# One attention kernel: scores of four row groups on four tiles of the array, and value sums of both row halves in one matmul

## What was changed

- Scores: a round takes the heads of four groups of 32 rows of `qT` and `kT` in turn, where a unit took those of one; 4 rounds of 64 matmuls replace 8 units of 32. A round fills both PSUM banks that were two buffers. One instruction on VectorE, GpSimd and ScalarE handles 768 columns where 384 were handled; the copy `Sm` and the maxima `mx` have one buffer, the probabilities two of twice the size.
- Value sums: the stationary operand has 49 columns on all 128 rows. Rows 0 to 47 hold the values of one head in columns 0 to 16, rows 64 to 111 those of another in columns 32 to 48, and the rest is zero; one matmul takes both row halves of the transposed probabilities. There are 128 such matmuls per group in place of 256.
- The zeros and ones of the value tiles are written before the loop.
- The embedding weights and the patch buffers lie in parts of `XNT` that are written late, which makes room for the larger tiles.
- The orders of the pieces in the queues of all engines are new. TensorE's begins with both halves of the embedding and scores 0. VectorE's turns the outputs of `s - 1` before it takes the first projection. Counts of semaphores follow.

The diff, cut to its core:

```diff
 KX = 768 // P
 UNITS = 8
 SLOTS = 8
+VW = 32 + D + 1
 SCALE = float(2 * E) ** -0.5
 MASKED = -3.0e38
 LN_EPS = 1e-5
...
         wq16 = sb("wq16", [P, 2, KT, QKV], F16)
         wo_sb = sb("wo_sb", [P, KT, E])
         wf_sb = sb("wf_sb", [P, KT, E])
-        tw_sb = sb("tw_sb", [P, KX, E])
+        tw_sb = XNT[:, ST - 4:ST - 2, :].rearrange("p s f -> p (s f)").rearrange("p (k e) -> p k e", k=KX)
         bq_sb = sb("bq_sb", [P, QKV])
         bo_sb = sb("bo_sb", [P, E])
         posb = sb("posb", [P, E])
...
         small = sb("small", [P, 48])
         half = small[:, 27:30]
 
-        xp = [sb(f"xp{i}", [P, KX, P]) for i in range(2)]
+        xp = [XNT[:, ST - 2 + i, :].rearrange("p (k m) -> p k m", k=KX) for i in range(2)]
         emb = [sb(f"emb{i}", [P, E]) for i in range(2)]
         st1 = sb("st1", [P, R, 6])
         mv1 = sb("mv1", [P, R, 2])
...
         kp = [sb(f"kp{i}", [P, J, 32]) for i in range(2)]
         qT = [sb(f"qT{i}", [P, 32 * S // 2]) for i in range(2)]
         kT = [sb(f"kT{i}", [P, 32 * S]) for i in range(2)]
-        vT = [sb(f"vT{i}", [P, 64, D + 1]) for i in range(2)]
-
-        Sm = [sb(f"Sm{i}", [P, SLOTS, S]) for i in range(2)]
-        mx = [sb(f"mx{i}", [P, SLOTS]) for i in range(2)]
-        Pr = [sb(f"Pr{i}", [P, SLOTS, SP2]) for i in range(2)]
+        vT = [sb(f"vT{i}", [P, 64, VW]) for i in range(2)]
+
+        Sm = sb("Sm", [P, 2 * SLOTS, S])
+        mx = sb("mx", [P, 2 * SLOTS])
+        Pr = [sb(f"Pr{i}", [P, 2 * SLOTS, SP2]) for i in range(2)]
         PT = [sb(f"PT{i}", [P, 4, 2 * S]) for i in range(2)]
         OT = sb("OT", [P, S, 32])
 
...
 
             if emb:
                 pe_embed(pe, s + 2, par, 0)
-            if prev:
-                pe_values(pe, s - 1, 1 - par, 6)
-            if cur:
-                pe_scores(pe, s, par, 0, None, prev)
-            if prev:
-                pe_turn(pe, s - 1, 1 - par, 7)
+                pe_embed(pe, s + 2, par, 1)
+            if cur:
+                pe_scores(pe, s, par, 0, prev)
             if s >= 2:
                 pe_turn_norm(pe, s - 2, 0)
-            if emb:
-                pe_embed(pe, s + 2, par, 1)
-            if cur:
-                pe_scores(pe, s, par, 1, 0, prev)
-                pe_scores(pe, s, par, 1, 1, prev)
+            if prev:
+                pe_turn(pe, s - 1, 1 - par, 7)
             if nxt:
                 pe_norm(pe, s + 1, 1 - par, 0, emb)
                 pe_norm(pe, s + 1, 1 - par, 1, emb)
             if prev:
+                pe_values(pe, s - 1, 1 - par, 6)
                 pe_values(pe, s - 1, 1 - par, 7)
             if cur:
-                pe_turn(pe, s, par, 0)
+                pe_scores(pe, s, par, 1, prev)
...
             pe_turn_norm(pe, ST - 1, 0)
             pe_turn_norm(pe, ST - 1, 1)
-        def pe_scores(pe, s, par, t, part, prev):
-
-            c, hh = t % 4, t // 4
-            if part != 1:
-                if t == 0:
-                    pe.wait_ge(qk_t, after(s, 6, 6))
-                if t >= 2 or prev:
-                    pe.wait_ge(s_ev, after(s, 8, t - 1))
-            for slot in range(SLOTS) if part is None else range(4 * part, 4 * part + 4):
-                for v in range(2):
-                    g = 16 * hh + 8 * (slot % 2) + 2 * (slot // 2) + v
-                    for low in range(2):
-                        mm = nc.tensor.matmul(psS[t % 2][64 * v:64 * v + S, slot, 0:S],
-                                              qT16[par][32 * c:32 * c + 32, g * S:(g + 1) * S],
-                                              kT16[par][32 * c:32 * c + 32, g * S:(g + 1) * S, 1 - low],
-                                              start=(low == 0), stop=(low == 1))
-            if part != 0:
-                mm.then_inc(s_mm, 1)
+        def pe_scores(pe, s, par, d, prev):
+
+            if d == 0:
+                pe.wait_ge(qk_t, after(s, 6, 6))
+            if d >= 1 or prev:
+                pe.wait_ge(s_ev, after(s, 4, d))
+            for kk in range(SLOTS):
+                g = SLOTS * d + kk
+                for low in range(2):
+                    for v in range(2):
+                        for hu in range(2):
+                            rows = slice(32 * (2 * v + hu), 32 * (2 * v + hu) + 32)
+                            mm = nc.tensor.matmul(psS[hu][64 * v:64 * v + S, kk, 0:S],
+                                                  qT16[par][rows, g * S:(g + 1) * S],
+                                                  kT16[par][rows, g * S:(g + 1) * S, 1 - low],
+                                                  start=(low == 0), stop=(low == 1))
+            mm.then_inc(s_mm, 1)
         def pe_turn(pe, us, up, un):
-            pe.wait_ge(s_exp, after(us, 8, un + 1))
+            pe.wait_ge(s_exp, after(us, 4, un // 2 + 1))
             if un > 0 or not (us == 0):
                 pe.wait_ge(p_ev, after(us, 8, un))
             for k in range(4):
-                mm = nc.tensor.transpose(psP[:, k, :], Pr[un % 2][:, 2 * k:2 * k + 2, :].rearrange("p a b -> p (a b)"),
+                mm = nc.tensor.transpose(psP[:, k, :], Pr[un // 2 % 2][:, 8 * (un % 2) + 2 * k:8 * (un % 2) + 2 * k + 2, :].rearrange("p a b -> p (a b)"),
                                          ident[:])
             mm.then_inc(p_mm, 1)
         def pe_values(pe, us, up, un):
-            c, hh = un % 4, un // 4
             pe.wait_ge(p_ev, after(us, 8, un + 1))
             if un == 0:
                 pe.wait_ge(v_ev, after(us, 4, 4))
-            if c == 0 and not (us == 0 and hh == 0):
+            if un % 4 == 0 and not (us == 0 and un == 0):
                 pe.wait_ge(o_ev, half_count(us, un))
+            bank = psO[un % 4 // 2]
             for kk in range(4):
+                at = (4 * (un % 2) + kk) * S
                 for v in range(2):
-                    g = c * 16 + (4 * hh + kk) * 2 + v
-                    for hu in range(2):
-                        mm = nc.tensor.matmul(psO[hu][32 * c:32 * c + D + 1, (2 * kk + v) * S:(2 * kk + v + 1) * S],
-                                              vT[up][64 * hu:64 * hu + S, g, :],
-                                              PT[un % 2][64 * hu:64 * hu + S, kk, S * v:S * v + S],
-                                              start=True, stop=True)
+                    mm = nc.tensor.matmul(bank[64 * v:64 * v + VW, at:at + S], vT[up][:, 32 * v + 4 * un + kk, :],
+                                          PT[un % 2][:, kk, S * v:S * v + S], start=True, stop=True)
             mm.then_inc(o_mm, 1)
...
             nc.scalar.activation(PT[un % 2][:].rearrange("p k (v s) -> p k v s", v=2),
                                  psP.rearrange("p k (v s) -> p k v s", v=2)[:, :, :, 0:S], ACT.Copy).then_inc(p_ev, 1)
-        def act_exp(act, s, t):
-
-            act.wait_ge(s_sub, after(s, 8, t + 1))
-            nc.scalar.activation(Pr[t % 2][:, :, 0:S], Pr[t % 2][:, :, 0:S], ACT.Exp).then_inc(s_exp, 1)
+        def act_exp(act, s, d):
+
+            act.wait_ge(s_sub, after(s, 4, d + 1))
+            nc.scalar.activation(Pr[d % 2][:, :, 0:S], Pr[d % 2][:, :, 0:S], ACT.Exp).then_inc(s_exp, 1)
         def act_values(act, s, par, part):
...
                 act.wait_ge(o_mm, after(s - 2, 8, 8))
             for q in range(2 * part, 2 * part + 2):
                 act.wait_ge(v_mm, after(s, 4, q + 1))
-                src = A_bank(par, 9 + q)[0:S, :].rearrange("p (e b u w) -> p u b w e", e=4, u=2, w=8)
+                src = A_bank(par, 9 + q)[0:S, :].rearrange("p (e v u w) -> p u v w e", e=4, v=2, u=2)
                 for hu in range(2):
-                    dst = vT[par][64 * hu:64 * hu + S, :, 4 * q:4 * q + 4].rearrange("p (b w) e -> p b w e", w=8)
+                    dst = vT[par][64 * hu:64 * hu + S, :, 32 * hu + 4 * q:32 * hu + 4 * q + 4].rearrange("p (v w) e -> p v w e", v=2)
                     a = nc.scalar.activation(dst, src[:, hu], ACT.Copy)
                 a.then_inc(v_ev, 1)
...
             power1(pool, 1)
             pool_low(pool, 0, 2)
-        def pool_less(pool, s, t, prev):
-
-            pool.wait_ge(s_max, after(s, 8, t + 1))
-            if t >= 2 or prev:
-                pool.wait_ge(p_mm, after(s, 8, t - 1))
-            nc.gpsimd.tensor_tensor(Pr[t % 2][:, :, 0:S], Sm[t % 2][:],
-                                    mx[t % 2][:].unsqueeze(2).to_broadcast([P, SLOTS, S]),
-                                    ALU.subtract).then_inc(s_sub, 1)
+        def pool_less(pool, s, d, prev):
+
+            pool.wait_ge(s_max, after(s, 4, d + 1))
+            if d >= 2 or prev:
+                pool.wait_ge(p_mm, after(s, 8, 2 * d - 2))
+            dst = Pr[d % 2][:, :, 0:S].rearrange("p (k u) s -> p u k s", u=2)
+            src = Sm[:].rearrange("p (u k) s -> p u k s", u=2)
+            top = mx[:].rearrange("p (u k) -> p u k", u=2).unsqueeze(3).to_broadcast([P, 2, SLOTS, S])
+            nc.gpsimd.tensor_tensor(dst, src, top, ALU.subtract).then_inc(s_sub, 1)
         def pool_bias(pool, s):
...
 
             if nxt:
```

(176 more changed lines are left out.)

## The computation

```python
h = concatenate([patches(x) @ W + b + pos_emb, txt], axis=1)      # 128 x 48 x 256
x = layernorm(h) @ W_qkv + b_qkv                                  # 128 x 48 x 768
q, k, v = split(x.reshape(128, 16, 48, 48), 3, axis=-1)
attn = softmax(q @ k^T * 512 ** -0.5 + causal_mask, axis=-1)
h = h + (attn @ v).reshape(128, 48, 256) @ W_out + b_out
# then h + ffn(layernorm(h)): ternary weights, inputs scaled by their global largest value
```

## Baseline

| what | value |
|---|---|
| time, median of 3 runs | 594.8 us (594.25 to 596.61) |
| the profiled execution: its own time, and the span of its profile | 597.31 us, 595.5 us |
| mean granted clock of TensorE | 0.951 |
| busy: TensorE matmuls, weight loads, VectorE, ScalarE, GpSimd | 543.6 (91%), 425.5, 480.9 (81%), 347.7 (58%), 259.5 (44%) us |
| TensorE, tenths busy in 40 slices of the span | 3479999999999999999999999999999998875697 |
| VectorE, the same | 3757888888888888888888888889898978634697 |
| one row maximum of 384 columns on VectorE (8 per iteration) | 553 ns |
| one subtraction of 384 columns on GpSimd (8 per iteration) | 830 ns |
| one exponential of 384 columns on ScalarE (8 per iteration) | 523 ns |
| weight load and matmul of one score | 96 ns, 180 ns |
| weight load and matmul of one value sum | 95 ns, 206 ns |

### One profiled run, no edit

How to read it: one execution, slowest core, us unless ns; L and a number is a source line. 1 busy time by engine, 2 the same in 40 slices (tenths; PEclk the granted TensorE clock), 3 DMA queues, 4 the chain that set the end, 5 groups by cost and what they waited for, 6 DMA issues and landing times.

```text
span 595.5 us, 23836 instructions
## 1 busy us (share of the span) xinstructions
PE 543.6 (91%) x10406; PEld 425.5 (71%) x10406; DVE 480.9 (81%) x936; ACT 347.7 (58%) x669; POOL 259.5 (44%) x313
## 2 busy tenths in 40 slices
PE   3479999999999999999999999999999998875697
PEld 3236777777777777777777777877777777753585
DVE  3757888888888888888888888889898978634697
ACT  0233757575767676676758484848585768451221
POOL 0142736363646454554546464646454554220000
PEclk9678999999999999999999999999999999866699
DMA  7211010101010101010101001010000000000144
GB/s 248 78 45 55 4 56 3 56 2 56 4 55 3 55 3 57 2 56 3 47 13 39 20 24 36 12 47 7 25 3 12 2 3 4 4 1 1 53 185 186
DMA packets 11847, 23.28 MB, mean 39 GB/s; under 512 B 2144, under 2 KB 5856, under 8 KB 11744
## 3 DMA queue, kind: packets, MB, share of 16 engines
q1 hardware_dynamic: 11744, 21.77, 10.9%
HBM read 13.37 MB, written 6.29 MB: 33 GB/s over the span
## 4 chain that ended last, share of the span: by engine, by line
PE 67%; DVE 12%; issue 9%; ACT 5%; POOL 3%; DMA 1%; SPq 1%; POOLq 0%; DVEq 0%; ACTq 0%
PE psA L440 14%; PE psO L401 11%; PE psS L372 8%; PE psPC L385 8%; PE psA L415 6%; PE psPC L481 6%; ACT vT L608 3%; POOL Pr L686 3%; DVE kT L908 3%; PE psS L1169 2%; DVE qT L908 2%; PE psPC L469 2%; PE psA L426 2%; PE psA L453 2%; DVE mx L817 2%
## 5 line engine op out<-in xcount | busy, mean ns | idle before, releaser
L686 POOL TENSOR_TENSOR Pr<-Sm,mx 128x384 f32<-128x384 f32 x128 | 106.2, 830 | 199.4 <-DVE mx L817 199.4
L440 PE MATMUL psA<-wq,hT 128*128 128x384 f16 x576 | 109.4, 333 | 1.5 <-DVE hT L831 1.5
L591 ACT ACTIVATE PT<-psPC 128x384 f32<-128x384 f32 x128 | 62.7, 490 | 80.4 <-PE psPC L385 80.0
L401 PE MATMUL psO<-PT,vT 48*17 48x48 f32 x4096 | 107.0, 206 | 2.7 <-ACT PT L591 2.7
L401 PEld LDWEIGHTS psO<-PT,vT 48*17 48x17 f32 x4096 | 90.2, 95 | 22.3 <-ACT PT L591 13.0
L385 PE MATMUL psPC<-ident,Pr 128*128 128x128 f32 x512 | 82.1, 284 | 2.3 <-ACT PT L591 1.2
L597 ACT ACTIVATE Pr<-Pr 128x384 f32<-128x384 f32 x128 | 66.9, 523 | 28.0 <-POOL Pr L686 27.8
L813 DVE SCALAR_TENSOR_TENSOR Sm<-psS,small,mask 128x384 f32<-128x384 f32 x128 | 76.5, 597 | 7.0 <-PE psS L372 5.6
L372 PEld LDWEIGHTS psS<-kT,qT 32*48 32x48 f16 x4096 | 63.9, 96 | 24.9 <-issue 19.2
L372 PE MATMUL psS<-kT,qT 32*48 32x48 f16 x4096 | 80.6, 180 | 0.1
L440 PEld LDWEIGHTS psA<-wq,hT 128*128 128x128 f16 x576 | 53.5, 99 | 35.1 <-issue 3.0
(11 more groups left out here) (103 smaller groups left out, 748.5 us busy)
## 6 DMA issues: line engine op xcount, KB each, us to landing
xp<-x_patches SPq DMA_DIRECT2D x16, 384.0 KB, 3.6
out<-H SPq DMA_DIRECT2D x16, 384.0 KB, 2.3
H<-txt_whole SPq DMA_DIRECT2D x16, 240.0 KB
H<-emb SPq DMA_DIRECT2D x32, 40.0 KB
tw_sb<-tok_w SPq DMA_DIRECT2D x1, 768.0 KB, 5.0
O<-w_qkv SPq DMA_DIRECT2D x1, 768.0 KB, 6.8
H<-emb SPq DMA_DIRECT2D x16, 48.0 KB
bq_sb<-b_qkv SPq DMA_DIRECT2D x1, 384.0 KB, 8.2
```

What stands on the lines that cost most here:

```text
L401: mm = nc.tensor.matmul(psO[hu][32 * c:32 * c + D + 1, (2 * kk + v) * S:(2 * kk + v + 1) * S], vT[up][64 * hu:64 * hu + S, g, :], PT[un % ...
L440: mm = nc.tensor.matmul(A_bank(par, 3 + 2 * r + ch)[:, 0:384], hT16[:, hw, k, r * P:(r + 1) * P], wq16[:, ww, k, ch * 384:(ch + 1) * 384], ...
L591: nc.scalar.activation(PT[un % 2][:].rearrange("p k (v s) -> p k v s", v=2), psP.rearrange("p k (v s) -> p k v s", v=2)[:, :, :, 0:S], ACT ...
L686: nc.gpsimd.tensor_tensor(Pr[t % 2][:, :, 0:S], Sm[t % 2][:], mx[t % 2][:].unsqueeze(2).to_broadcast([P, SLOTS, S]), ALU.subtract).then_in ...
```

## Measured

The kernel now needs 5.0% less time.

The changed kernel takes 566.09 us (median of 4, 565.33 to 567.01), against 595.7 us before in the same comparison: a ratio of 0.950, interval 0.947 to 0.953. The profiled execution took 566.17 us for a span of 564.3 us.

What follows compares the result with a forecast made beforehand. TensorE's queue was taken to bound the loop, VectorE sharing it after the change; 2.1 us saved over 15.5 iterations gave 594.8 - 32 + 4 = about 567 us; predicted 568, 8 times in 10 between 548 and 594.

Steps and rivals of the forecast that it cites:

- TensorE bounds the loop: Loop: TensorE's queue bounds it, VectorE close behind at about 88% busy; TensorE's iteration falls from 30.7 to about 27.4 us.
- The value sums, 6.3 us per iteration to 3.8: TensorE, loop: 128 value matmuls replace 256, 3.2 to 5.2 us per iteration, likeliest 3.8, saving 2.5.
- The scores, 0.8 of 4.1 us: TensorE, loop: still 256 score matmuls at 16 ns, perhaps issue-limited; four row tiles save only 0.8 us of 4.1.
- VectorE saves 1.4 of 27 us: VectorE, loop: four evictions and four maxima instead of eight save some 1.4 us per iteration, to 25.6.
- A stall of VectorE of 3 us: VectorE waits for the last unit's output half before evicting any projection; 3 us stall, iteration 28.6 us, bound shared.
- The zeros ahead of the loop: Head: zeroing all value tiles takes 11.5 us of VectorE, mostly hidden by waits; 3 to 5 us remain.
- The way to slower: Single-buffered scores: four 0.8 us TensorE waits and 41 ns value matmuls give 32.5 us iterations, about 625 us; slower 0.13.
- the full 41: TensorE: cost in ns of a 48-column value matmul alone, from transpositions, if column tiles do not overlap down to 24.7 ns.

## Looking back

### Why the prediction held, and where its terms were off

The forecast was 568 us (548 to 594), faster with a chance of 0.80; measured were 566.1 us. The main cause of the gain is the placement of the small matmuls on the array: with the new rounds, order and zeros kept and only the tiles put back to those of before, the kernel took 600.7 us, 34.6 us more than the changed one and no less than the 595.7 us of before. By the profiles the loop became 36.8 us shorter (511.0 to 474.2), of which 32.7 are the tiles and 4.1, within what single profiles can tell, the larger rounds and the order; the head gave 5.1 us back. The forecast gave the tiles of the scores 0.8 us per iteration and put the rest down to half as many value matmuls: two of its terms were reached by wrong reasons.

- **TensorE bounds the loop, and its saving is the gain.** Right in the main. TensorE was busy for 30.4 of 30.7 us per iteration and saved 3.7 us of it; the forecast was 3.3. The period fell by 2.55 us.
- **The value sums, 6.3 us per iteration to 3.8.** Measured 6.1 to 3.7 us, but not because half the matmuls are gone. The forecast took the 24.7 ns between value matmuls as the pace at which such matmuls can follow each other at best. With the halves in two matmuls again, 256 per iteration, but their sums on four groups of columns in turn, a run of 64 took 0.80 us and one of 32 took 0.46, and the kernel 567.8 us. With the same matmuls writing one group of 32 columns, 64 took 1.32 to 1.35 us and 32 took 0.79, 24.7 ns each, and the kernel 586.3 us. So 24.7 ns was the price of sending every sum of a unit to the same columns, in runs of 32. Of the 2.4 us saved, longer runs gave 0.5 (6.1 to 5.6) and the columns 2.2 (5.6 to 3.4); the merged operand took 0.3 more on TensorE (3.7). That the saving came out as forecast (2.5) is luck. The operand of two blocks and zeros, the visible part of the change, earns 1.7 us at most over two plain matmuls on separate columns, and its zeros cost more than that ahead of the loop. A kernel with the split sums and without zeros was not run; an estimate from 567.8 us and the 4.5 us that moving half of the zeros to GpSimd gave is 563 us. By the Trainium skill, "TensorEngine Tiling (Array Packing)", section "Tiling Modes", different tiles can load weights and multiply in parallel. The traces agree where neighbours used different columns (64 in 0.80 us); where they used different rows (0 to 47 and 64 to 111) but the same columns, 64 took 1.32 to 1.35 us.
- **The scores, 0.8 of 4.1 us, since they may be limited by issue.** Mis-sized, and the reason was wrong. A score matmul took 16.0 ns before and 9.5 ns in the changed kernel, with as many instructions: 1.9 us per iteration less (4.3 to 2.4). With every score of a round read from one row group it was 14.2 ns and the kernel took 579.9 us, so the four row groups are worth 1.2 us per iteration and 13.8 us of time. The other 0.7 us came from longer runs: before, 32 scores in a run took 0.51 us and 16 took 0.31; on one row group 64 took 0.91.
- **VectorE saves 1.4 of 27 us by fewer instructions.** It saved 1.7 (26.9 to 25.2 us per iteration). Two evictions of 384 columns took 1,192 ns, one of 768 takes 1,012.
- **A stall of VectorE of 3 us makes the iteration 28.6 us.** The iteration is 28.15 us, and VectorE idles for 3.0 us of it, but only 1.0 us of that is the wait for the output half that was named. The rest is short waits for the embedding (0.7), the projections' low halves on GpSimd (0.7) and others. What took back part of TensorE's saving on its own queue is the wait of the value transpositions for ScalarE's copies into `vT`: 1.2 us per iteration, 0.2 before. With all score and value matmuls on their old tiles, 3.0 us more of them lengthened the iteration by 2.05 us; so about two thirds of what these matmuls save shows. Of the missing 1.0 us, 0.7 stands in TensorE's other pieces, as its busy time fell by 2.3 us only, and 0.3 in its idle time. Why was not isolated, nor was a kernel run whose loop has less work for VectorE.
- **The zeros ahead of the loop cost 3 to 5 us.** The loop started 5.1 us later; the zeros took 10.6 us of VectorE where the forecast had 11.5. With half of them written by GpSimd the loop started at 45.16 us, as before the change (45.01), and the kernel took 561.6 us.
- **The way to slower: before each transposition a chain of eviction, maximum, subtraction and exponential of some 4.4 us, for which TensorE waits four times 0.8 us per iteration.** The four take 4.3 us together (1.01, 0.95, 1.48 and 0.84), but the waits did not come: those of TensorE's transpositions for an exponential sum to 5.0 us in the whole kernel. A value matmul cost 27 ns and not the full 41.

The total hides misses that partly cancel. The forecast took 32 us off the loop and added 4 ahead of it; the profiles show 36.8 off the loop, 5.1 more ahead of it and 0.5 more in the tail. The scores saved 1.1 us per iteration more than forecast, and TensorE's other pieces gave 0.6 of that back (3.7 us of busy time saved, 4.3 in the runs of scores and value sums).

### What to carry to other kernels

Where many small matmuls follow each other on TensorE, read their distance from a run in the chain of waits and look at which rows and columns of the array consecutive ones use: here, in runs of 64, the same 32 columns for all sums of a unit meant about 21 ns, four column groups in turn 12.5 ns, and one row group against four 14.2 against 9.5 ns. Compare runs of one length: a run of 32 showed 24.7 and 14.4 ns for the same two placements of the value sums. Change the placement first, since it costs no instruction and no zeros, before merging operands into larger ones. And a distance seen in a trace is a bound on what the engine can do only when nothing that the kernel chose, such as the destination, sets it.

### What the runs showed of the hardware

- Value matmuls that took the two halves of the rows in turn and wrote different banks, but the same 32 columns, followed each other by 24.7 ns in runs of 32 and by 20.6 to 21.1 ns in runs of 64 (1.32 to 1.35 us); different rows and banks alone did not bring the 14.4 and 12.5 ns of four column groups (0.46 and 0.80 us).
- A matmul with a stationary operand of 128 rows and 49 columns and 48 moving columns in 32 bits follows the next by 27 ns when two column halves take turns (32 in 0.87 us); two matmuls of 48 rows and 17 columns on four column groups do the same work in 25 ns (64 in 0.80 us).
- Score matmuls of 32 rows, 48 stationary and 48 moving columns in 16 bits, all on one group of rows, took 0.31 us for 16, 0.51 for 32 and 0.91 for 64: 12.5 ns each and 0.11 us per run. On four groups of rows in turn 64 took 0.61 us.
- A write of 3,072 values of 32 bits into each of 64 partitions takes 2.62 us on VectorE and 2.65 us on GpSimd.
